# The second layer's routing, shared expert and row scatters placed inside the steps of the convolution

### What is the reference?

```python
x = x + _L0_attn_ref(_layernorm(x), ...)
x = x + _L0_ffn_ref(_layernorm(x), ...)
x = x + _L1_attn_ref(_layernorm(x), ...)
x = x + _L1_ffn_ref(_layernorm(x), ...)

def _L1_attn_ref(x, ...):
    x_proj = x @ in_w + in_b
    h = gelu(x @ mod_w1 + mod_b1)
    mod = h @ mod_w2 + mod_b2
    modulated = x_proj * mod
    y = irfft(rfft(modulated) * rfft(kernel))
    return y @ out_w + out_b

def _L1_ffn_ref(x, ...):
    scores = softmax(xt @ gate_w.T)
    top_scores, sel = top_k(scores, 2)
    routed_in = xt[token_idx] * top_scores_sorted[:, None]
    # for each expert e, on the rows that chose it:
    h = silu(xe @ w1[e]) * (xe @ w3[e]);  out_routed += h @ w2[e]
    out = (silu(xt @ w1s) * (xt @ w3s)) @ w2s
    return out.at[token_idx].add(out_routed)
```

### Which lines change?

The stage `route_and_shared_phase` is no longer called for layer 1. Its work is done per group of 8 tiles inside the convolution's steps, with a seventh lag `W` behind the logits, so that there are 14 steps. A token's slot no longer comes from counts over all tokens: each class takes whole tiles ("pages") of 128 slots as its rows arrive, and each step ranks its group's rows, takes new pages where a class has filled its last one, and moves the ranks beyond a page's end to the new page. The rows of a group go from two buffers straight to `sorted_x`; the table in HBM is gone. The convolution's own norm is applied by ScalarE (`normalise3`) where VectorE did it. The choice of the two experts is rewritten in fewer VectorE instructions. The steps that a loop ran on each engine are written out, and the order of the work in a step is new on every engine, with a new assignment of the eight PSUM banks. The diff, cut to its core:

```diff
-def chosen_pairs(env, m, onehot):
...
-def convolution_phase(nc, ctx, env, m0, m1, pairs):
+def convolution_phase(nc, ctx, env, m0, m1):
...
-    A, B, L, M, Y, Z = 3, 2, 1, 0, -1, -2
+    A, B, L, M, Y, Z, W = 3, 2, 1, 0, -1, -2, -3
...
-    USES = ([("proj", M)] * 2 + [("up", M)] * 4 + [("spec", Y)] * 2 + [("up", M)] * 4 + [("x4T", Z)] * 2
-            + [("x3T", L)] * 2 + [("out", Y)] * 2 + [("logits", Z)] + [("mod", M)] * 2 + [("back", Y)] * 2)
+    USES = [("rank", 0, W), ("gate", 1, W), ("proj", 1, M), ("gate", 0, W), ("spec", 1, Y), ("up", 4, M),
+            ("spec", 0, Y), ("up", 0, M), ("up", 1, M), ("proj", 0, M), ("up", 3, M), ("up", 5, M),
+            ("up", 2, M), ("shared_up", 1, W), ("out", 0, Y), ("x4T", 0, Z), ("shared_up", 0, W), ("shared_down", 1, W),
+            ("out", 1, Y), ("up", 6, M), ("up", 7, M), ("x4T", 1, Z), ("shared_down", 0, W), ("logits", 0, Z),
+            ("x3T", 0, L), ("mod", 0, M), ("mod", 1, M), ("back", 0, Y), ("x3T", 1, L), ("back", 1, Y)]
...
+        def gate(c, half):
+            if on(c, W):
+                copied(pe, c - 1, "x4T", half)
+                dst, done = fill(c, "gate", half)
+                nc.tensor.matmul(dst[:, :], m1.w.shared_gu[:, 0, :], xn4T[:, half * 512:(half + 1) * 512],
+                                 start=True, stop=True).then_inc(done, 1)
+        def shared_up(c, half):
+            if on(c, W):
+                copied(pe, c - 1, "x4T", half)
+                dst, done = fill(c, "shared_up", half)
+                nc.tensor.matmul(dst[:, :], m1.w.shared_gu[:, 1, :], xn4T[:, half * 512:(half + 1) * 512],
+                                 start=True, stop=True).then_inc(done, 1)
+        def shared_down(c, half):
+            if on(c, W):
+                copied(pe, c, "shared_up", half)
+                dst, done = fill(c, "shared_down", half)
+                for t in range(4):
+                    last = nc.tensor.matmul(dst[:, t * D:(t + 1) * D], hidden[:, half, t * P:(t + 1) * P],
+                                            m1.w.shared_down[:, 0, :], start=(t == 0), stop=(t == 3),
+                                            skip_group_check=True)
+                last.then_inc(done, 1)
+        def rank(c):
+            if on(c, W):
+                pe.wait_ge(pairs_made, 2 * (c + W) + 2)
+                dst, done = fill(c, "rank", 0)
+                picked = pairs[(c + W) % 2].rearrange("p t e -> p (t e)")
+                nc.tensor.matmul(dst[:, 0:COLS], w.before[:, :], picked[:, :], start=True, stop=False,
+                                 skip_group_check=True)
+                for back_by in range(1, GT + 1):
+                    last = nc.tensor.matmul(dst[:, back_by * CL:COLS + CL], w.ones_bf[:, :],
+                                            picked[:, 0:COLS + CL - back_by * CL], start=False,
+                                            stop=(back_by == GT), skip_group_check=True)
+                last.then_inc(done, 1)
+        def step(c):
+            rank(c)
+            gate(c, 1)
+            project(c, 1)
+            gate(c, 0)
+            spectrum(c, 1)
+            up(c, 4)
+            spectrum(c, 0)
+            up(c, 0)
+            up(c, 1)
+            project(c, 0)
+            up(c, 3)
+            up(c, 5)
+            up(c, 2)
+            shared_up(c, 1)
+            mix_channels(c, 0)
+            transpose4(c, 0)
+            shared_up(c, 0)
+            shared_down(c, 1)
+            mix_channels(c, 1)
+            up(c, 6)
+            up(c, 7)
+            transpose4(c, 1)
+            shared_down(c, 0)
+            logits(c)
+            transpose3(c, 0)
+            modulate(c, 0)
+            modulate(c, 1)
+            back(c, 0)
+            transpose3(c, 1)
+            back(c, 1)
+        for c in range(-A, NSTEP - W):
+            step(c)
...
+        def normalise3(c, half):
+            if on(c, L):
+                q = c + L
+                act.wait_ge(shift0_done, q + 1)
+                if q > 0:
+                    full(act, c - 1, "x3T", half)
+                for t in range(4 * half, 4 * half + 4):
+                    nc.scalar.activation(xn3[:, t, :], X[:, q * GT + t, :], ACT.Identity,
+                                         bias=shift0[:, t:t + 1], scale=rstd0[q % 2][:, t:t + 1]
+                                         ).then_inc(xn3_done, 1)
...
-                    nc.scalar.activation(xT[:, bass.ds((q + Z) * GTOK + half * 512, 512)], src[:, :], ACT.Copy)
...
+        def silu(c, half):
+            if on(c, W):
+                if on(c - 1, W):
+                    copied(act, c - 1, "shared_up", half)
+                src, done = full(act, c, "gate", half)
+                nc.scalar.activation(gate_s[:, half, :], src[:, :], ACT.Silu).then_inc(done, 1)
+        def copy_ranks(c):
+            if on(c, W):
+                need(act, slot_pool, SLOT_POOL * (c + W - 1) + 2)
+                src, done = full(act, c, "rank", 0)
+                nc.scalar.activation(rank_rows.rearrange("p t e -> p (t e)")[:, :], src[:, 0:COLS + CL], ACT.Copy
+                                     ).then_inc(done, 1)
+        def step(c):
+            copy_ranks(c)
+            silu(c, 0)
+            silu(c, 1)
+            gelu(c, 4)
+            gelu(c, 1)
+            gelu(c, 0)
+            normalise4(c, 0)
+            gelu(c, 3)
+            gelu(c, 5)
+            normalise4(c, 1)
+            copy4(c, 0)
+            normalise3(c, 0)
+            copy_out(c, 1)
+            copy_out(c, 0)
+            gelu(c, 2)
+            copy4(c, 1)
+            gelu(c, 7)
+            gelu(c, 6)
+            exponent(c)
+            normalise3(c, 1)
+            copy3(c, 0, ())
+            copy3(c, 1, ())
...
-                    nc.vector.tensor_scalar(xn3[:, t, :], X[:, (q + L) * GT + t, :], mv[:, 0, t, 0:1],
-                                            rstd[:, 0, t:t + 1], ALU.subtract, ALU.mult).then_inc(xn3_done, 1)
...
+        def pick_two(c):
+            if on(c, Z):
+                below = soft[:, :, 0:E]
+                chain(nc.vector.scalar_tensor_tensor(out=mark[:, :, :], in0=below, scalar=0.0, in1=power,
+                                                     op0=ALU.is_equal, op1=ALU.mult))
+                chain(nc.vector.tensor_reduce(col(FIRST), mark[:, :, :], AX.X, ALU.max))
+                chain(nc.vector.tensor_tensor(one[:, :, :], mark[:, :, :], wide(col(FIRST)), ALU.is_equal))
+                chain(nc.vector.scalar_tensor_tensor(out=rest[:, :, :], in0=one[:, :, :], scalar=-1e38, in1=below,
+                                                     op0=ALU.mult, op1=ALU.add))
+                chain(nc.vector.tensor_reduce(col(DROP), rest[:, :, :], AX.X, ALU.max))
+                chain(nc.vector.tensor_tensor(mark[:, :, :], rest[:, :, :], wide(col(DROP)), ALU.is_equal))
+                chain(nc.vector.tensor_tensor(mark[:, :, :], mark[:, :, :], power, ALU.mult))
+                chain(nc.vector.tensor_reduce(col(SECOND), mark[:, :, :], AX.X, ALU.max))
+                chain(nc.vector.tensor_tensor(col(LATER), col(FIRST), col(SECOND), ALU.is_lt))
+                chain(nc.vector.tensor_tensor(soft[:, :, E], col(LATER), col(DROP), ALU.mult))
+                chain(nc.vector.tensor_tensor(soft[:, :, E + 1], col(DROP), soft[:, :, E], ALU.subtract))
+                nc.vector.tensor_tensor(col(CODE), col(FIRST), col(SECOND), ALU.add).then_inc(choice, 1)
+                chosen[0] += 1
+        def name_pair(c):
+            if on(c, Z):
+                q = c + Z
+                dve.wait_ge(choice, CHOICES * q + EXPONENTS)
+                need(dve, slot_dve, SLOT_DVE * (q - 1))
+                if q > 1:
+                    full(dve, c - 1, "rank", 0)
+                into = pairs[q % 2][:, :, :]
+                nc.vector.tensor_tensor(into, w.pair_code[:, :].unsqueeze(1).broadcast_to([P, GT, CL]),
+                                        col(CODE).unsqueeze(2).broadcast_to([P, GT, CL]), ALU.is_equal
+                                        ).then_inc(pairs_made, 2)
+        def weigh_two(c):
+            if on(c, Z):
+                q = c + Z
+                dve.wait_ge(soft_exp, q + 1)
+                chain(nc.vector.tensor_reduce(col(TOTAL), soft[:, :, 0:E], AX.X, ALU.add))
+                chain(nc.vector.reciprocal(col(TOTAL), col(TOTAL)))
+                need(dve, rows_out[q % 2], 16 * GT * (q // 2))
+                chain(nc.vector.tensor_tensor(rows[q % 2][:, :, D:D + 2], soft[:, :, E:E + 2],
+                                              col(TOTAL).unsqueeze(2).broadcast_to([P, GT, 2]), ALU.mult))
+                assert chosen[0] == CHOICES * (q + 1), chosen
...
+        def new_pages(c):
+            if on(c, W):
+                q = c + W
+                dve.wait_ge(slot_pool, SLOT_POOL * q + 1)
+                link(nc.vector.scalar_tensor_tensor(out=taken[:, :], in0=row(SUM), scalar=float(P - 1),
```

(229 more changed lines are left out.)

563 lines of the change are left out of this document (312 added, 251 removed).

### Where does the old version spend its time?

How to read it: one execution, slowest core, us unless ns; L and a number is a source line. 1 busy time by engine, 2 the same in 40 slices (tenths; PEclk the granted TensorE clock), 3 DMA queues, 4 the chain that set the end, 5 groups by cost and what they waited for, 6 DMA issues and landing times. The chain is left out here.

```text
span 1382.6 us, 32151 instructions
## 1 busy us (share of the span) xinstructions
PE 1120.5 (81%) x9138; PEld 835.0 (60%) x9139; DVE 889.5 (64%) x2521; ACT 599.0 (43%) x1398; POOL 737.3 (53%) x969
## 2 busy tenths in 40 slices
PE   1599999999999974888999879888883366299996
PEld 0477777777777642555666456767762134188885
DVE  4487888888888645323666367778775643066664
ACT  1166667676766551112444124444432111154442
POOL 5477777777787532772666323322111057555554
PEclk9899999999999987999999779899996589599998
DMA  9555656565656419841222162323010522333331
GB/s 207 134 128 136 144 139 150 137 149 140 149 141 148 117 32 287 248 131 38 80 75 75 35 185 62 93 91 96 16 32 16 139 72 104 104 96 107 100 98 43
DMA packets 174016, 154.72 MB, mean 112 GB/s; under 512 B 22713, under 2 KB 160684, under 8 KB 168704
## 3 DMA queue, kind: packets, MB, share of 16 engines
q1 hardware_dynamic: 161344, 132.39, 37.5%
q0 software_dynamic: 10560, 21.27, 4.5%
q10 hardware_dynamic: 2048, 0.27, 0.2%
HBM read 82.79 MB, written 67.53 MB: 109 GB/s over the span
## 5 line engine op out<-in xcount | busy, mean ns | idle before, releaser
L715 DVE TENSOR_REDUCE neg_max<-s 128x2 f32<-128x512 f32 (+1 forms) x384 | 246.0, 676 | 13.0 <-PE s L287 12.8
L504 ACT ACTIVATE probs<-st 128x512 f32<-128x512 f32 x384 | 215.6, 596 | 63.2 <-PE st L310 60.1
L774 POOL TENSOR_SCALAR_AFFINE_SELECT probs<-probs 128x512 f32<-128x512 f32 x256 | 158.9, 636 | 85.7 <-ACT probs L504 85.3
L287 PE MATMUL s<-Ks,Qs 128*128 128x128 bf16 (+1 forms) x1536 | 156.1, 225 | 34.2 <-DMA Qs<-zeros_bf 32.9
L1280 PE MATMUL e_gb<-e_gu,e_xsT 128*128 x522 | 178.6, 453 | 0.5 <-DVE e_h L1335 0.2
L310 PE MATMUL st<-Qs,Ks 73*128 73x256 bf16 (+1 forms) x1024 | 151.4, 251 | 3.3 <-DMA Qs<-shiftT 0.5
L287 PEld LDWEIGHTS s<-Ks,Qs 128*128 128x128 bf16 (+1 forms) x1536 | 116.1, 100 | 60.6 <-DMA Qs<-zeros_bf 25.0
L1139 POOL DMA_INDIRECT e_sorted_x<-e_stage,e_slot_i x128 | 123.4, 964 | 47.6 <-issue 33.8
L1317 ACT ACTIVATE e_gate<-e_gb,e_xs 128x128 f32<-128x128 f32 (+1 forms) x261 | 94.3, 397 | 113.4 <-PE e_gb L1280 113.4
L944 PE MATMUL e_r<-xT,e_shared_gu 128*128 (+1 forms) x192 | 97.4, 647 | 56.1 <-DVE logits L1086 27.4
L1240 POOL DMA_INDIRECT out<-e_ys,e_at x91 | 89.4, 983 | 76.8 <-issue 37.0
(11 more groups left out here) (206 smaller groups left out, 2185.6 us busy)
## 6 DMA issues: line engine op xcount, KB each, us to landing
Ks<-k_parts SPq DMA_DIRECT2D x96, 192.0 KB
Qs<-q_parts SPq DMA_DIRECT2D x96, 192.0 KB
e_sorted_x<-pad SPq DMA_DIRECT2D x8, 1560.0 KB, 9.2
e_xs<-e_sorted_x SPq DMA_DIRECT2D x41, 264.0 KB, 2.8
e_stage<-table SPq DMA_DIRECT2D x32, 264.0 KB, 5.0
k_parts<-parts SPq DMA_DIRECT2D x32, 192.0 KB, 2.1
q_parts<-parts SPq DMA_DIRECT2D x32, 192.0 KB, 2.4
e_xf<-e_sorted_x SPq DMA_DIRECT2D x22, 256.0 KB, 2.9
```

The lines of the kernel that those rows point to most:

```text
L287: last = nc.tensor.matmul(dst[:, at:at + P], Qs[p][rows, h0 + h, t * P:(t + 1) * P], Ks[p][rows, h0 + h, k * P:(k + 1) * P], start=(at == ...
L504: nc.scalar.activation(probs[g][:, part * 512:(part + 1) * 512], st_bank[i % ST_BANKS][:, :], ACT.Exp, scale=scale).then_inc(exp_done, 1)
L715: nc.vector.tensor_reduce(by_tile[:, t, h1:h1 + nh], s_bank[i % S_BANKS][:, 0:nh * (t + 1) * P].rearrange("p (h k) -> p h k", h=nh), AX.X, ...
L774: nc.gpsimd.affine_select(out=tile, in_=tile, compare_op=ALU.is_ge, fill=0.0, base=0, pattern=[[0, GH], [1, P]], channel_multiplier=-1).th ...
```

### How long did it take before?

| | |
|---|---|
| median of 3 runs | 1388.4 us (1388.03 to 1390.56) |
| the profiled execution | 1384.4 us, its span 1382.6 us |
| granted TensorE clock, mean | 0.922 of full speed |
| TensorE busy | 1120.5 us, 81% |
| VectorE busy | 889.5 us, 64% |
| ScalarE busy | 599.0 us, 43% |
| GpSimd busy | 737.3 us, 53% |

### What was predicted before the run?

It took the old routing stage as bound by GpSimd's scatters and the full steps by TensorE. Its terms, -114 + 25 + 5 + 22 = -62 us, gave 1326 us, 1306 to 1346 us eight times in ten.

### Faster or slower?

The kernel now needs 4.6% less time.

| | before | after |
|---|---|---|
| median | 1388.22 us (4 runs, 1387.88 to 1390.56) | 1324.9 us (4 runs, 1319.34 to 1328.25) |
| ratio to before | | 0.9536, 95% interval 0.9502 to 0.9571 |
| the profiled execution, its span | 1384.4 us, 1382.6 us | 1328.25 us, 1326.5 us |
| granted TensorE clock, mean | 0.922 | 0.943 |

The account below looks back on a forecast made before the run.

Parts of the forecast that it names:

- The stage is bound by its scatters: Second layer's routing stage behind the convolution: 64 GpSimd scatters fill its 83 us part; removing the whole stage saves 114 us.
- Five full steps grow from about 31 to 36 us, +25 us: Convolution's full steps carrying the shared expert: some 34 us of TensorE each, expected to last 36, plus 25 us.
- The drain grows by 5 us and one step of 22 us is added, +27 us: Convolution's end: two draining steps mostly fit the work, plus 5 us; one step added for the last group, 22 us.
- Nothing is lost ahead of the full steps: Convolution's first steps, before the five full ones: the prediction's sum had no term for them.
- The experts are untouched: Experts' stage behind the convolution and routing: claimed unchanged, with no term in the sum.
- ScalarE's norm: Convolution's steps: ScalarE at 15 us takes the norm, the SiLUs and one more table load, to about 20 us.

### Why was the prediction right, and where its terms were not?

The forecast was 1326 us in a range from 1306 to 1346 us, and the measurement is 1324.9 us. The main cause is the one that it named: a routing stage of 114 us behind the convolution is gone from the path, and its work fits into the convolution's steps. The new order of the steps is not what gained: with the routing stage put back behind the reordered convolution the kernel took 1405.8 us, 20 us more than the 1385.7 us of the kernel before, so the move itself is worth 81 to 83 us.

*The stage is bound by its scatters.* Right. With the shared expert left out of the kernel before, the stage had 1.3 us of TensorE in 80 us and the kernel took 1380.5 us, only 5 us less. The stage's length was the 64 scatters and the slots ahead of them.

*Five full steps grow from about 31 to 36 us, +25 us.* This step failed. They took 160.6 us in place of 158.9 us, +1.7 us. The sum had added the shared expert's time in the old stage to TensorE's busy time in the old steps, 34 us in all, and put 2 us on top. But the old steps were not bound by TensorE's throughput: it waited 22.3 us in five of them, and part of its busy time was work at the lower clock (0.92 in the mean). The moved work went into those waits, and the clock held 1.00, at which all of a step's products, old and new, took 31.2 us. With the shared expert left out of the changed kernel the same five steps took 161.1 us, at a clock of 0.93, against 160.6 us at 1.00 with it. The kernel took 1321.0 us, and the intervals of the two ratios overlap (0.947 to 0.955 and 0.950 to 0.957). Taking out 6.5 us of products per step bought nothing that can be measured. The clock is part of this: in the one step in which it was 1.00 in both kernels, the step without these products took 28.5 us and the one with them 31.4 us.

By the Trainium skill, page "TensorE: Matmul & The Clock Gate", section "A second HAM failure mode: psum-queue depth-cycling", a TensorE that pauses briefly but often between groups of matmuls swings between its clock levels. The trace agrees: in the run without the shared expert TensorE waited 16.5 us in the five steps, never longer than 0.9 us at a time, and the clock was 0.90 in three of them. The waits here were for ScalarE and VectorE.

*The drain grows by 5 us and one step of 22 us is added, +27 us.* Under-sized. From the last full step to the experts' first product the kernel took 89.3 us, where the forecast gives 164.8 - 114 + 27 = 77.8 us, so this term was 38.5 us. The two steps of the drain took 56.6 us in place of 48.5 us; most of the miss is in the step that was added. Its 32.7 us, from 1111.0 to 1143.7 us, are nearly all GpSimd's:

```profile
1111.00 1.10 POOL L2244 DMA_INDIRECT e_sorted_x<-xn,e_slot_i  x1 [4.34 <-DVE c_small L2019]
...
1120.98 0.33 POOL L2221 TENSOR_SCALAR c_paging<-c_paging 128x28 f32<-128x28 f32 x1
...
1128.90 1.08 POOL L2244 DMA_INDIRECT e_sorted_x<-xn,e_slot_i  x1 [1.75 <-issue]
...
1137.88 0.96 POOL L2244 DMA_INDIRECT e_sorted_x<-xn,e_slot_i  x1 [0.30 <-issue]
...
1143.74 0.45 PE L1272 MATMUL e_xb<-ident,e_xs 128*128 128x128 f32 x1 [11.51 <-DMA e_xs<-e_sorted_x]
```

The scatters of the seventh group took 10.0 us, the slots of the last group, which stand behind them, 7.9 us, the last group's scatters 9.9 us, and 4.9 us more passed until the experts' rows had been read back. The forecast's added step had the scatters of the last group alone. Earlier in the drain the deviation of the eighth group stood behind the sixth group's scatters for 8.6 us. Holding those scatters back removed 6.5 us of this wait and lengthened another by 4 us, and the kernel took 1323.0 us, no measurable gain. That the order of the seventh group's scatters and the last group's slots costs this time is read from the trace; no run changed it.

*Nothing is lost ahead of the full steps.* Missed: the forecast had no term for it. The first steps took 7.8 us more. The moved work is not the cause, as with the routing stage put back they took 9.0 us more than before. VectorE waited 8.0 us in two of them for the rows of layer 0's experts, which it had not waited for before. The transfers that clear the slots are larger now (2470 against 1560 KB each, 12.2 against 9.2 us to landing) and share the DMA engines with those rows; that they cause the wait is argued and was not tested. The norm on ScalarE seems to have a part too: in the two kernels that had it on VectorE these steps took 102.5 and 102.6 us in place of 105.4 us.

*The experts are untouched.* Right as far as can be seen: they took 182.8 against 180.3 us, but 182.2 us in the kernel before without its shared expert, whose experts are the same code.

The sum: -114 + 1.7 + 38.5 + 7.8 + 2.5 = -63.5 us, against a forecast of -62 us. The full steps were over-sized by 23 us and the others under-sized by 22 us, so the closeness of the time is in part luck.

*ScalarE's norm* had been counted only as room on the engine. It is worth more than that, depending on the place of its rival: with the norm on VectorE ahead of the statistics the kernel took 1346.7 us, 22 us more than changed; ahead of the logits it took 1329.0 us, which is within the uncertainty of the changed kernel. In the first place the eight instructions took 5.1 us in place of 2.1 us beside three GpSimd adds, the longest of 2.3 us, and TensorE waited 5.1 us for what stood behind them.

### What carries over to other kernels?

Where an engine is 85% busy in a step but waits in it, don't add new work to its busy time: look at what ends its waits, and at the clock that its busy time was measured at. Work that fills the waits can be free, and work taken out can give nothing back. Here the clock went up with the added work; in the one step that had the same clock with and without it, 6.5 us of products still cost 2.9 us. A serial stage bound by one engine's instructions is worth hiding even when it carries much work of another engine, and the cost then shows in the last steps, where nothing is left to hide it. Small work can cost by its place in an engine's order, and by what another engine does at that moment, more than by its length.

### What did the hardware show that was not expected?

TensorE's products ran faster in a kernel with more of them: a full step's 64 products of the modulation took 7.3 us with the shared expert in the step (clock 1.00) and 9.0 us in a step without it (clock 0.90), and the router's 16 took 1.9 and 3.05 us.

VectorE's eight norm instructions, of 335 ns each in the median, took 5.1 us beside three GpSimd adds of 1.27, 0.69 and 2.34 us. Those that started during one of these adds lasted until it ended; the longest in that run took 2387 ns. By the Trainium skill, page "SBUF — State Buffer", section "SBUF: two separate sides", VectorE and GpSimd share a pair of ports under an exclusive lock: a VectorE instruction in a two-port mode or with two inputs in SBUF and a GpSimd instruction exclude each other for a whole instruction, and the second one blocks. The trace agrees for these adds. It does not agree for every GpSimd instruction: placed elsewhere in the step, the norm ran beside one on 128x8 elements that the profile lists at 1.75 us (times on GpSimd are rough), and its instructions there took 333 to 335 ns; in the whole run they took at most 434 ns.
